# Turning 15 block rows by VectorE squares and SBUF transfers instead of TensorE transposes

**Trace summary.** How to read it: one execution, slowest core, us unless ns; L and a number is a source line. 1 busy time by engine, 2 the same in 40 slices (tenths; PEclk the granted TensorE clock), 3 DMA queues, 4 the chain that set the end, 5 groups by cost and what they waited for, 6 DMA issues and landing times.

```text
span 980.3 us, 12646 instructions
## 1 busy us (share of the span) xinstructions
PE 964.5 (98%) x4190; PEld 753.8 (77%) x4190; DVE 675.7 (69%) x816; ACT 445.9 (45%) x519; POOL 32.9 (3%) x32
## 2 busy tenths in 40 slices
PE   7999999999999999999999999999999999999997
PEld 3456777888887788888878888887888888877786
DVE  5999999899986555445465555455665555478996
ACT  1134345445445444444354444344444344357874
POOL 0110112010000000000000000000000000000000
PEclk9999999999999999999999999999999999999999
DMA  9999988886564666656556566665656656668992
GB/s 342 403 331 271 315 312 278 296 286 241 193 218 155 218 211 198 213 203 205 193 197 234 197 208 198 194 210 174 236 195 208 214 200 197 206 210 311 398 404 99
DMA packets 69566, 234.61 MB, mean 239 GB/s; under 512 B 7552, under 2 KB 11904, under 8 KB 69504
## 3 DMA queue, kind: packets, MB, share of 16 engines
q1 hardware_dynamic: 63072, 222.92, 64.9%
q0 software_dynamic: 2448, 8.91, 4.1%
q10 hardware_dynamic: 3984, 1.97, 0.7%
HBM read 231.67 MB, written 2.10 MB: 238 GB/s over the span
## 4 chain that ended last, share of the span: by engine, by line
PE 92%; DVE 4%; DMA 2%; issue 1%; ACT 1%; SPq 0%; DVEq 0%; ACTq 0%
PE p_cur L761 16%; PE p_cur L763 16%; PE p_cur L762 16%; PE p_next L761 10%; PE p_next L763 10%; PE p_next L762 10%; PE p_cur L746 5%; PE p_cur L773 3%; DMA raw<-a_pieces 2%; DVE col_sum L510 2%; PE p_turn L817 1%; PE p_first L828 1%; PE p_rows L783 1%; PE p_deg L794 1%; DVE a_lo L516 1%
## 5 line engine op out<-in xcount | busy, mean ns | idle before, releaser
L516 DVE TENSOR_TENSOR a_lo<-raw,a_hi 128x1024 fp32r<-128x1024 f32 x368 | 443.8, 1226 | 238.4 <-ACT a_hi L388 234.4
L388 ACT ACTIVATE a_hi<-raw 128x1024 fp32r<-128x1024 f32 x368 | 378.1, 1055 | 329.4 <-PE p_next L763 293.5
L761 PE MATMUL p_cur<-a_hi,v_hi 128*128 128x512 f32 x722 | 298.6, 414 | 0.7 <-issue 0.6
L763 PE MATMUL p_cur<-a_hi,v_lo 128*128 128x512 f32 x722 | 281.8, 390 | 0.0
L762 PE MATMUL p_cur<-a_lo,v_hi 128*128 128x512 f32 x722 | 281.3, 390 | 0.0
L761 PE MATMUL p_next<-a_hi,v_hi 128*128 128x512 f32 x448 | 180.5, 403 | 1.2 <-DVE v_lo L608 1.1
L763 PE MATMUL p_next<-a_hi,v_lo 128*128 128x512 f32 x448 | 174.7, 390 | 0.0
L762 PE MATMUL p_next<-a_lo,v_hi 128*128 128x512 f32 x448 | 174.4, 389 | 0.0
L761 PEld LDWEIGHTS p_cur<-a_hi,v_hi 128*128 128x128 f32 x722 | 135.6, 188 | 37.4 <-issue 10.7
L762 PEld LDWEIGHTS p_cur<-a_lo,v_hi 128*128 128x128 f32 x722 | 135.7, 188 | 35.4 <-issue 8.9
L763 PEld LDWEIGHTS p_cur<-a_hi,v_lo 128*128 128x128 f32 x722 | 135.5, 188 | 29.1
(11 more groups left out here) (104 smaller groups left out, 329.5 us busy)
## 6 DMA issues: line engine op xcount, KB each, us to landing
raw<-a_pieces SPq DMA_DIRECT2D x416, 512.0 KB, 4.4
col_sum<-a_pieces POOLq DMA_DIRECT2D x17, 512.0 KB, 7.5
yt<-x_nat SPq DMA_DIRECT2D x8, 256.0 KB, 10.5
vt<-x_t SPq DMA_DIRECT2D x8, 256.0 KB, 7.2
out<-nat ACTq DMA_DIRECT2D x7, 256.0 KB, 7.5
th<-theta SPq DMA_DIRECT2D x1, 320.0 KB, 11.8
out<-nat SPq DMA_DIRECT2D x2, 64.0 KB, 1.6
out<-nat ACTq DMA_DIRECT2D x2, 64.0 KB, 1.6
```

The lines of the kernel that those rows point to most:

```text
L388: nc.scalar.activation(a_hi[:, slot(i), :], raw[:, i % RAW_SLOTS, :], ACT.Copy).then_inc(hi_ready, 1)
L516: nc.vector.tensor_tensor(a_lo[:, slot(i), :], raw[:, i % RAW_SLOTS, :], a_hi[:, slot(i), :].bitcast(F32), ALU.subtract).then_inc(lo_ready, 1)
L761: nc.tensor.matmul(bank[:], vh, hi, start=starts and t == 0, stop=False)
L763: ins = nc.tensor.matmul(bank[:], vl, hi, start=False, stop=ends and t == PT - 1)
```

**Starting point.**

| what | value |
|---|---|
| time, median of 3 runs | 981.71 us (981.43 to 982.04) |
| the profiled execution's own time | 982.14 us |
| its span | 980.3 us |
| TensorE busy (PE) | 964.5 us, 98% |
| VectorE busy (DVE) | 675.7 us, 69% |
| ScalarE busy (ACT) | 445.9 us, 45% |
| share of PE in the chain that ended last | 92% |
| DMA queue q1 (SyncE's) | 63072 packets, 222.92 MB, 64.9% of 16 engines |

**Task.**

```python
# layer 0: A' = a*adj + (1-a)*I, rows divided by their sums
x = layernorm(x + relu(inv_deg[:, None] * A_prime @ x @ W.T + b))
# layer 1, L = adj
tx = [x, L @ x]
for _ in range(2, 5):
    tx.append(2.0 * (L @ tx[-1]) - tx[-2])
out = layernorm(x + einsum('kni,kio,k->no', stack(tx), theta, coeff))
```

**Change tried.** Steps g with 8 <= g < 32 whose place in the sweep is 2 to 6 (five in each of three sweeps, 15 in all) are no longer turned by TensorE. VectorE transposes the 32 x 32 squares of the joined row in place into `squares` (half of the tile `nat`, idle in these sweeps), SyncE issues 16 transfers from SBUF to SBUF that put the squares in their places in `tiles` (the other half), each of 32 partitions x 4 tiles x 32 numbers, and ScalarE and VectorE read `tiles` where they read `p_turn`. The squares are turned one position after the row's last product; ScalarE and VectorE take up the landed row nine positions after it (before: two positions for all). The transfers go on SyncE's queue, among the loads of `raw`. The other nine rows of the middle sweeps stay as they were.

```diff
+def by_queue(g):
+    return NB <= g < (SWEEPS - 1) * NB and 2 <= g % NB <= NB - 2
...
+            elif by_queue(g):
+                stages = [(1, "turn"), (9, "land")]
...
+        squares, tiles = nat[:, 0, :], nat[:, 1, :]
+        SQ = 32
...
         @block.sync
         def _(sp):
+            def move_squares(g):
+                k = queue_at[g]
+                sp.wait_ge(squares_turned, k + 1)
+                if k == 0:
+                    sp.wait_ge(turned, turned_due[NB])
+                else:
+                    sp.wait_ge(v_lo_ready, queue_rows[k - 1] + 1)
+                for p in range(P // SQ):
+                    for c in range(P // SQ):
+                        sp.dma_start(
+                            tiles[c * SQ:(c + 1) * SQ, :].rearrange("i (t f) -> i t f", t=MT)[:, :, p * SQ:(p + 1) * SQ],
+                            squares[p * SQ:(p + 1) * SQ, :].rearrange("i (t n) -> i t n", t=MT)[:, :, c * SQ:(c + 1) * SQ],
+                        ).then_inc(landed, 16)
+
             for i, pc in enumerate(pieces):
+                for g in queue_rows:
+                    if i == steps[g]["last"] + RAW_SLOTS + AHEAD + 1:
+                        move_squares(g)
...
+                elif kind == "land":   # ScalarE
+                    act.wait_ge(landed, 16 * (P // SQ) ** 2 * (queue_at[g] + 1))
+                    nc.scalar.activation(v_hi[:, (s + 1) % 2, col(n)], tiles, ACT.Copy).then_inc(v_hi_ready, 1)
-                elif kind == "turn" and s < SWEEPS - 1:
+                elif kind == "turn" and s < SWEEPS - 1 and g not in queue_at:
...
-                src = p_first[:] if s == 0 else p_turn[:]
+                src = p_first[:] if s == 0 else tiles if g in queue_at else p_turn[:]
...
-                elif kind == "first" or kind == "turn" and g >= NB:
+                elif kind == "turn" and g in queue_at:   # VectorE
+                    k, s, n = queue_at[g], steps[g]["s"], steps[g]["n"]
+                    dve.wait_ge(joined, g + 1)
+                    if k == 0:
+                        dve.wait_ge(turned, turned_due[NB])
+                    else:
+                        dve.wait_ge(landed, 16 * (P // SQ) ** 2 * k)
+                    nc.vector.transpose(squares, vt[:, s % 2, col(n)]).then_inc(squares_turned, 1)
+                elif kind in ("first", "land") or kind == "turn" and g >= NB:
                     split_v_lo(g)
...
-                elif kind == "turn":   # TensorE
+                elif kind == "turn" and i not in queue_at:
                     turn(i)
```

More of the change, by code:

```diff
@@ L113, in made @@
     def made(g):
-        return ("first" if steps[g]["s"] == 0 else "turn", g)
+        return ("first" if steps[g]["s"] == 0 else "land" if by_queue(g) else "turn", g)
     def close(key):
@@ L198, in graph_layers @@
     LAST = len(steps) - 1
+    queue_rows = [g for g in range(len(steps)) if by_queue(g)]
+    queue_at = {g: k for k, g in enumerate(queue_rows)}
+    turned_due = {g: sum(1 for q in range(g + 1) if q not in queue_at) for g in range(len(steps))}
     tail = range(len(pieces) - TAIL, len(pieces))
@@ L267, in graph_layers @@
         stored = [sem(f"stored{q}") for q in range(2)]
+        squares_turned, landed = sem("squares_turned"), sem("landed")
         half_done, half_joined, half_turned = sem("half_done"), sem("half_joined"), sem("half_turned")
@@ L463, in _ @@
                 elif kind == "turn" and s == 0:
-                    act.wait_ge(turned, g + 1)
+                    act.wait_ge(turned, turned_due[g])
                     nc.scalar.copy(yt[:, col(n)], p_turn[:]).then_inc(vt_copied, 1)
@@ L468, in _ @@
                     nc.scalar.activation(v_hi[:, 1, col(n)], p_first[:], ACT.Copy).then_inc(v_hi_ready, 1)
-                elif kind == "turn" and s < SWEEPS - 1:
-                    act.wait_ge(turned, g + 1)
+                elif kind == "land":
+                    act.wait_ge(landed, 16 * (P // SQ) ** 2 * (queue_at[g] + 1))
+                    nc.scalar.activation(v_hi[:, (s + 1) % 2, col(n)], tiles, ACT.Copy).then_inc(v_hi_ready, 1)
+                elif kind == "turn" and s < SWEEPS - 1 and g not in queue_at:
+                    act.wait_ge(turned, turned_due[g])
                     nc.scalar.activation(v_hi[:, (s + 1) % 2, col(n)], p_turn[:], ACT.Copy).then_inc(v_hi_ready, 1)
@@ L703, in _ @@
                 elif kind == "turn" and g >= FINAL:
-                    dve.wait_ge(turned, g + 1)
+                    dve.wait_ge(turned, turned_due[g])
                     dve.wait_ge(rstd_ready, ln_index(g))
```

**Estimate beforehand.** The prediction took TensorE's chain of matmul waits to bound the middle sweeps; 15 x 0.44 = 6.6 us would all leave the end, with the added work hidden. It forecast 975.4 us, range 973.6 to 988.

**Outcome.** The edit saved 0.7% of the run time.

The changed kernel takes 974.66 us (median of 4 runs, 973.92 to 974.94) against 981.77 us (4 runs, 981.43 to 982.04): a ratio of 0.993 with a 95% interval of 0.9918 to 0.9941, that is 5.8 to 8.1 us less. Its profiled execution took 973.92 us, with a span of 972.1 us.

What follows compares the result with a forecast made beforehand.

Steps and rivals of the forecast that it cites:

- What a turn costs TensorE: In the middle sweeps' chain of waits, a row's four overlapping transposes take 0.44 us; fifteen rows lose 6.6 us.
- VectorE's part: VectorE, about half idle in the middle sweeps, gets 15 transposes of 128x512, some 0.7 us each.
- What an issue costs SyncE: On SyncE's queue, each of a row's 16 transfers takes 0.34 us to issue, 5.5 us a row.
- That a row is in place when it is asked for: At the landing, a row is in place 7 to 8 us after its squares; eight positions give 11 us.
- That nothing of this reaches the end: At the kernel's end, all 6.6 us should be gained if nothing new enters TensorE's chain; added work lies elsewhere.
- What the packets cost the DMA engines: On the 16 DMA engines, some 40% idle, a row's 16 x 128 packets at 28 ns take about 3.6 us.
- Later loads of the matrix: Loads of `raw` behind the transfers come 4 to 6 us later, hidden by eight slots holding over 10 us of work.
- The rival, a row that lands 16 to 20 us after its squares: At landing, transfers serialize at about 1 us each; 15 stalls of 1 to 2 us, about 995 us; slower: chance 0.23.

**Why the prediction was right in its sum, and where a step of it was wrong.**

The main cause: TensorE bounds the middle sweeps, and 15 groups of four transposes no longer stand between its matmuls. With those transposes put back beside the squares and transfers, unread, the kernel took 981.52 us, as the kernel before with 981.45 us in the same comparison; with neither transposes nor squares nor transfers it took 974.78 us, as the changed kernel with 974.66 us. So the transposes are worth 6.7 to 6.9 us (981.52 less 974.78 and 974.66), and what replaced them costs the end nothing that shows: the 0.12 us between the last two kernels is less than runs of one kernel differ (1 to 2 us). The forecast was 975.4 us, and 974.66 us were measured; the sum, 981.7 less 6.6, gives 975.1, and for the 0.3 us between the prediction gives no reason.

- **What a turn costs TensorE: right.** The prediction took 0.44 us from the chain of waits for the four transposes of a row, 15 x 0.44 = 6.6 us. Measured were 7.1 us between the medians, with an interval of 5.8 to 8.1 us, and 7.0 us, or 0.47 us a turn, between the first and last row of the middle sweeps in the two traces. By the durations in the kernel before (ns min/median/max in the line below) the same four transposes are 4 x 272 ns = 1.09 us and would have given 16 us; they overlap, and each takes some 0.11 us of the engine. The Trainium skill's page "TensorE: Matmul & The Clock Gate", section "Part 4: PE-mode transpose", gives about 275 ns for one of 128x128 (bf16) in a kernel; the trace agrees for the duration (272 ns, f32 here), but that is not the time one takes from the engine here.

```profile
L817 PE MATMUL p_turn<-ident,vt x108: 270/272/273, 321.0 to 935.2; 128*128 128x128 f32 x108
```

- **VectorE's part: right.** Some 0.7 us was taken for its transpose of a row (128x512) in squares of 32 x 32; it took 711 ns. It lies off the path.
- **What an issue costs SyncE: mis-sized.** For each of the 16 transfers of a row within SBUF the prediction took 0.34 us from the stores of 64 KB. They took 0.60 us each, 10.4 us a row and not 5.5, and a row's tiles could be read 11.5 to 12.7 us after its squares and not after 7 to 8.
- **That a row is in place when it is asked for: wrong.** Between the squares and the reading of the landed row the order of work has eight uses of a piece, 1.4 us of TensorE each, and these 11 us were to cover the transfers. ScalarE waited at every one of the 15 landings, 52.7 us in all, up to 4.4 us at a time, and VectorE behind it 37.4 us. Both sides of the comparison were off: the row came later, and ScalarE, which runs ahead of TensorE in the same order, came to the landing 8.3 to 8.7 us after the squares and not after 11.
- **That nothing of this reaches the end: right, but for another reason than the one given.** It was not those eight uses of a piece that hid the transfers, since they were overrun. It was that ScalarE and VectorE split the pieces of the matrix ahead of TensorE, a lead that the prediction did not count; to that extent the right outcome was luck. A wait of 3.5 us a row ate into that lead without using it up, and both caught up: ScalarE's idle time ahead of its splits, in wait for TensorE to free their slots, was 311.3 us with neither transposes nor transfers and 259.0 us in the changed kernel, 52.3 us less for the 52.7 us at the landings. With twice the transfers ScalarE waited 14.9 us a row, and there the lead was used up: TensorE stood 69 us more.
- **What the packets cost the DMA engines: overrated twofold.** 28 ns a packet was taken from the queue that stored the output, 3.6 us of the 16 engines a row. With twice the transfers there is a stretch in which only they run; by it a packet took some 13 ns, and the 16 transfers of a row 1.9 us. The Trainium skill's page "DMA: Bandwidth & Descriptors", section "Why small descriptors are slow (HBM only)", says that transfers within SBUF do not suffer the penalty of small descriptors. The trace does not bear this out for transfers of 16 KB, and the measurement decides: in runs of 128 bytes they moved 25 GB/s at a DMA share of 0.18, and the loads of the matrix 424 GB/s at 1.04, so a byte took 2.9 times as much of the engines' time.
- **Later loads of the matrix: hidden as forecast, but later.** They were to come 4 to 6 us later behind a row's transfers. They are issued up to 10.4 us later and land in 5.3 instead of 4.4 us. SyncE had stood 650.1 us in wait for a free slot of `raw`, and that wait fell to 457.5 us. TensorE's wait for loads was 5.9 us before and 6.1 us after.
- **The rival, a row that lands 16 to 20 us after its squares: did not come.** The prediction let transfers go one after another at about 1 us each, a figure that no row gave, and put the time at 995 us, outside its own range. They were issued one after another, every 0.65 us (10.4 / 16), and the rows landed 11.5 to 12.7 us after their squares. A row that lands as late as 16 to 20 us was not tried. With twice the transfers the first row landed some 22 us after its squares, and the time was 1076.63 us in the one run made. The rival's price, 15 stalls of 1 to 2 us, has no term for the clock: TensorE stood 2.6 to 8.6 us in each of the 15 rows, and behind each stall its granted clock fell (0.50 in the 2 us after the first). Of the 102.7 us that the span grew, 33.6 are TensorE being busy longer with the same instructions.

**What to carry to other kernels.**

Price an instruction on a pipelined engine by its slot in the chain of waits, not by its duration: here 0.44 us, and not 1.09 us, for four transposes. The work taken off the bounding engine was won in full here because what replaced it stayed inside the lead that the other engines have on it; so measure that lead (a wait of 3.5 us a row was free and one of 14.9 us was not; nothing between was tried), and not only their idle share. Beyond the lead a stall costs more than its idle time: here TensorE stood 69.1 us and then lost another 33.6 us, at the lower clock behind its stalls. Price transfers where they run alone: the total of their queue grew by 5 to 13 us only, for packets that took some 28 us (15 x 1.9), so the loads' packets in the same total took less time. Why they did was not tried.

**What the runs showed of the hardware that was not expected.**

- A transfer of 16 KB within SBUF (32 partitions, runs of 128 bytes) takes SyncE 601 ns to issue, against about 340 ns for a store of 64 KB and 0.33 us for one load of 512 KB: what an issue costs does not follow from the bytes. Which property of the access pattern sets it was not tried.
- The transfers of 16 KB within SBUF, in runs of 128 bytes, took some 13 ns of one DMA engine a packet: 0.18 of the 16 engines at 25 GB/s, where loads of 512 KB moved 424 GB/s at 1.04.
- In the run with twice the transfers, after 2.73 us without matmuls, the granted clock was 0.50 (1.2 GHz) in the next 2 us, 0.75 on average in the 2 us after that, and 1.00 (2.4 GHz) again behind them.
